# Row transforms on 98 cosine and 98 sine parts, recombined by sum and difference

**Profiler page.** How to read it: one execution, slowest core, us unless ns; L and a number is a source line. 1 busy time by engine, 2 the same in 40 slices (tenths; PEclk the granted TensorE clock), 3 DMA queues, 4 the chain that set the end, 5 groups by cost and what they waited for, 6 DMA issues and landing times. The chain is left out here.

```text
span 171.5 us, 3959 instructions
## 1 busy us (share of the span) xinstructions
PE 154.7 (90%) x1612; PEld 114.0 (66%) x1612; DVE 100.2 (58%) x258; ACT 77.6 (45%) x158; POOL 82.1 (48%) x77
## 2 busy tenths in 40 slices
PE   6799999997965899999998969678999999999892
PEld 2472224686953649867786848457998898589860
DVE  1001564353798700058898979997989514673583
ACT  2023131124069638896541574800999314652510
POOL 8999998880066894050505000401799993000000
PEclk9999999999999699999999999996599999999999
DMA  5999940000000002221112100000000000000037
GB/s 135 306 351 294 231 99 4 0 4 0 0 2 0 2 0 49 51 51 38 40 43 51 46 21 0 4 0 4 2 0 4 0 0 0 4 0 0 0 125 245
DMA packets 9534, 9.45 MB, mean 55 GB/s; under 512 B 2086, under 2 KB 7387, under 8 KB 9516
## 3 DMA queue, kind: packets, MB, share of 16 engines
q1 hardware_dynamic: 8828, 7.86, 17.1%
q10 hardware_dynamic: 688, 1.34, 2.7%
HBM read 6.05 MB, written 1.57 MB: 44 GB/s over the span
## 5 line engine op out<-in xcount | busy, mean ns | idle before, releaser
L490 ACT ACTIVATE vx<-bank 32x384 f32<-32x384 f32 (+6 forms) x46 | 22.7, 502 | 16.0 <-PE bank L677 10.0
L1093 DVE TENSOR_SCALAR arena<-bank,row_bias,parity 128x512 f32<-128x512 f32 x12 | 9.2, 806 | 22.9 <-PE bank L720 17.6
L1194 DVE TENSOR_REDUCE w_row_v<-bank 128x12 f32<-128x384 f32 x16 | 8.8, 550 | 17.8 <-PE bank L869 17.7
L436 POOL TENSOR_TENSOR act_split<-x1t,act_split 97x512 fp32r<-97x512 f32 (+1 forms) x6 | 7.6, 1273 | 14.1 <-ACT act_split L490 13.8
L869 PE MATMUL bank<-kx,arena 128*32 128x256 f32 (+1 forms) x256 | 11.9, 329 | 2.3 <-issue 2.3
L827 PE MATMUL bank<-act_split,table_split 97*128 97x512 f32 (+1 forms) x54 | 13.7, 404 | 0.2 <-POOL act_split L436 0.2
L584 ACT ACTIVATE arena<-arena 128x768 f32<-128x768 f32 x8 | 6.8, 844 | 12.9 <-DVE arena L1196 12.9
L827 PEld LDWEIGHTS bank<-act_split,table_split 97*128 97x128 f32 (+1 forms) x54 | 10.0, 190 | 3.0 <-ACT vx L490 0.4
L869 PEld LDWEIGHTS bank<-kx,arena 128*32 128x32 f32 x256 | 7.5, 109 | 6.6 <-issue 2.9
L846 PE MATMUL bank<-w_v,x1t 97*128 97x192 f32 (+1 forms) x64 | 11.3, 328 | 0.0
L420 POOL TENSOR_TENSOR rstd<-var_eps,power 128x2 f32<-128x2 f32 x8 | 5.6, 695 | 12.0 <-DVE var_eps L1080 11.7
(11 more groups left out here) (132 smaller groups left out, 353.9 us busy)
## 6 DMA issues: line engine op xcount, KB each, us to landing
x_nat<-x_nat_dram SPq DMA_DIRECT2D x4, 384.0 KB, 8.9
kx<-arena SPq DMA_DIRECT2D x48, 32.0 KB, 2.0
out_dram<-arena SPq DMA_DIRECT2D x8, 192.0 KB, 2.0
arena<-x_t_dram ACTq DMA_DIRECT2D x2, 512.0 KB, 7.4
arena<-x_t_dram SPq DMA_DIRECT2D x2, 512.0 KB, 9.4
w_row_qk<-w_row_qk_dram ACTq DMA_DIRECT2D x1, 288.0 KB, 7.3
w_qk<-w_qk_dram SPq DMA_DIRECT2D x1, 288.0 KB
mix_in<-mix_in_dram SPq DMA_DIRECT2D x1, 224.0 KB, 7.9
```

The source lines that it names most:

```text
L436: o = pool.tensor_tensor(x_split[k, 1, ct, :], x1t[k, ct, n], x_split[k, 0, ct, :], ALU.subtract)
L490: return act.activation(o, i, ACT.Copy)
L1093: o = dve.tensor_scalar(r["k"][:, p, par, :], pb[(2 * p + 1) % 6][:, :], row_bias[:, PAIRS + p:PAIRS + p + 1], parity[:, par:par + 1], ALU ...
L1194: dve.tensor_reduce(cmax[:, t, :], sc, AX.X, ALU.max).then_inc(cmax_dve, 1)
```

**Starting point.**

- time, median of 3 runs: 172.8 us (172.41 to 173.35)
- the profiled execution: 173.29 us, with a span of 171.5 us
- TensorE matmul busy: 154.7 us (90% of the span)
- TensorE weight load busy: 114.0 us (66%)
- VectorE busy: 100.2 us (58%)
- ScalarE busy: 77.6 us (45%)
- GpSimd busy: 82.1 us (48%)

**Reference program.**

```python
def _dht(x):
    f = jnp.fft.fftn(x)                 # here over 32 rows, 64 columns and 192 channels
    return f.real + f.imag
X_k = _dht(xf).reshape(B, H, W, nb, bs)              # nb = 8 blocks of bs = 24 channels
X_nk = jnp.roll(jnp.flip(xf, axis=(1, 2)), shift=(1, 1), axis=(1, 2)).reshape(B, H, W, nb, bs)
a, an = X_k[:, r0:r1, :kept], X_nk[:, r0:r1, :kept]  # 17 of the 64 columns are kept
o1_k, o1_nk = relu(...), relu(...)                   # block products of a and an with w1, plus b1
o2_k = ...                                           # block products with w2, plus b2
o2_nk = ...
s = o2_k + o2_nk
s = jnp.sign(s) * jnp.maximum(jnp.abs(s) - 0.01, 0.0)
full = zeros.at[:, r0:r1, :kept].set(s)
out = _dht(full) / full.size + x
```

**Change tried.** The row transforms work on the channel frequencies as they leave the channel transform, 98 of them (0 to 48, and 48 to 96), with the cosine and the sine part in separate PSUM banks. The evictions of the channel transforms become one instruction each. After the forward row transform ACT copies the sine bank into a tile, and DVE writes the four quarters as sums and differences of the cosine bank and that tile. The upper quarters then lie in mirrored order, for which the first mixing's weights are laid out anew. After the inverse row transform the same is done with 98 partitions, and the eviction of the transposes (`side`) puts the upper half into its order.

```diff
 EPS = 1e-5
 SPARSITY = 0.01
 CQ = C // 4
+EDGE = CQ + 1
+HALF = 2 * EDGE
 QSTEP = 64
...
 
-    gamma = 2 * np.pi * np.outer(np.arange(C), np.arange(HALF)) / C
...
-                   [("st", [2, NF]), ("p2", [2, C]), ("uv", [2, 2 * NF])])
+                   [("st", [2, NF]), ("p2", [2, HALF]), ("uv", [2, 2 * NF])])
         f3 = carve(x1t[:, :, :].rearrange("p a n -> p (a n)"), [("uvt", [S // 2, C])])
         a_an = f1["a_an"]
+        sine = f1["y1"][:, 0, :]
 
         def uv_at(ct, k0, n):
 
-            return f2["uv"][0:CH, ct, :].rearrange("p (h k) -> p k h", h=S)[:, k0:k0 + n, :]
+            return f2["uv"][0:HALF, ct, :].rearrange("p (h k) -> p h k", h=S)[:, :, k0:k0 + n]
+
+        def sine_at(k0, n):
+
+            return sine[0:HALF, S * k0:S * (k0 + n)].rearrange("p (h k) -> p h k", h=S)
 
 
...
-            src = lpb[CF_BANK[i]][0:m, 0:n * 2 * HALF].rearrange("p (g w k) -> p g w k", g=n, w=2)
-            dst = f1["p"][0:m, 2 * i:2 * i + n].rearrange("p g w (t q) c -> p g w t q c", q=2)[:, :, :, :, ::-1, 0:CQ]
-            lower = (src[:, :, :, 0:CH].rearrange("p g w (q c) -> p (g w) q c", q=2),
-                     dst[:, :, :, 0].rearrange("p g w q c -> p (g w) q c"))
-            mirrored = [(src[:, :, w, HALF - 1:0:-1].rearrange("p g (q c) -> p g q c", q=2), dst[:, :, w, 1])
-                        for w in range(2)]
-            return [lower] + mirrored
+            src = lpb[CF_BANK[i]][0:m, 0:n * 2 * HALF].rearrange("p (x c) -> p x c", c=EDGE)
+            dst = f1["p"][0:m, 2 * i:2 * i + n].rearrange("p g w (q c) -> p (g w q) c", q=2)[:, :, 0:EDGE]
+            return src, dst
 
...
             dst = p2_split[:, part, 2 * i:2 * i + 2] if i < 2 else f2["p2"][0:m].unsqueeze(1)
-            return [(src, dst[:, :, :, 0:HALF])] + [(src[:, :, w, HALF - 2:0:-1], dst[:, :, w, HALF:C]) for w in range(2)]
+            return src, dst
+
+        def side(j, odd):
+
+
+            src = lpb[2 * j + odd][0:4 * KW, 0:4 * HALF].rearrange("p (g q c) -> p g q c", g=4, q=2)
+            at = slice(0, CH) if odd == 0 else slice(C - 1, CH - 1, -1)
+            dst = f3["uvt"][0:4 * KW, 4 * j:4 * j + 4, at].rearrange("p g (q c) -> p g q c", q=2)
+            return src[:, :, :, odd:odd + CQ], dst
 
 
...
             pool.memset(z2[:, :, :, CQ:QSTEP], 0.0).then_inc(z2_zero, 1)
             pool.wait_ge(z2_zero, 1)
             pool.wait_ge(cs_mm, 4 * NCH)
-            pool.memset(f1["p"][:, :, :, :, CQ:QSTEP], 0.0).then_inc(p_zero, 1)
+            pool.memset(a_an[32:QSTEP, 1, :], 0.0).then_inc(p_zero, 1)
             pool.wait_ge(p_zero, 1)
+            pool.memset(f1["p"][:, :, :, EDGE:QSTEP], 0.0).then_inc(p_zero, 1)
+            pool.wait_ge(p_zero, 2)
...
             for i in range(0, 5, 2):
                 act.wait_ge(cf_mm, i + 1)
                 n, m = (2, 128) if i < 4 else (1, 64)
-                (lower, to_lower), (cosm, to_cosm), (sinm, to_sinm) = spectrum(i, n, m)
-                copy(to_lower, lower)
-                copy(to_cosm, cosm)
-                act.activation(to_sinm, sinm, ACT.Copy, scale=-1.0).then_inc(cf_act, 1)
+                src, dst = spectrum(i, n, m)
+                copy(dst, src).then_inc(cf_act, 1)
 
             for h in range(2):
-                act.wait_ge(hf_mm, 2 * h + 1)
-                for rows, qt in ((slice(0, QSTEP), 1), (slice(QSTEP, CG), 0)):
-                    o = copy(a_an[rows, qt, PART[h]], lpb[HF_BANK[h][0]][rows, 0:PART[h].stop - PART[h].start])
-                o.then_inc(hf_act, 1)
+                act.wait_ge(hf_mm, h + 1)
+                copy(sine[0:CG + 1, PART[h]], lpb[HF_BANK[h][1]][0:CG + 1, 0:PART[h].stop - PART[h].start]).then_inc(hf_act, 1)
             def first_mixing_out(i):
...
                 act.wait_ge(ci_mm, i + 1)
-                (lower, to_lower), (cosm, to_cosm), (sinm, to_sinm) = inverse_spectrum(i, 0)
-                copy(to_lower, lower)
-                copy(to_cosm, cosm)
-                act.activation(to_sinm, sinm, ACT.Copy, scale=-1.0).then_inc(ci_act, 1)
-
-            for j in range(2):
-                act.wait_ge(hi_mm, 3 * j + 1)
-                copy(uv_at(0, 16 * j, 16), lpb[HI_BANK[0][j]][0:CH, :].rearrange("p (k h) -> p k h", h=S)).then_inc(hi_act, 1)
-
-            for j in range(0, 8, 2):
-                act.wait_ge(ut_mm, j + 1)
-                copy(f3["uvt"][0:4 * KW, 2 * j:2 * j + 2, :],
-                     lpb[j][0:4 * KW, 0:2 * C].rearrange("p (g c) -> p g c", g=2)).then_inc(ut_act, 1)
+                src, dst = inverse_spectrum(i, 0)
+                copy(dst, src).then_inc(ci_act, 1)
+
+            for i, (k0, n, bank) in enumerate(((0, 16, lpb[HI_BANK[1][0]][:, :]), (32, 2, lpb[7][:, 64:128]),
+                                               (16, 16, lpb[HI_BANK[1][1]][:, :]))):
+                act.wait_ge(hi_mm if n == 2 else hi_sine, i + 1)
+                copy(sine_at(k0, n), bank[0:HALF].rearrange("p (k h) -> p h k", h=S)).then_inc(hi_act, 1)
+
+            for j, ready in enumerate((1, 2, 5, 7)):
+                act.wait_ge(ut_mm, ready)
+                src, dst = side(j, 0)
+                copy(dst, src).then_inc(ut_act, 1)
 
         @block.tensor
...
                 n = 64 * (g - 4 * h)
-                for ct in range(2):
-                    for w, tab in enumerate((h_fwd_cos, h_fwd_sin)):
-                        mm = pe.matmul(lpb[HF_BANK[h][ct]][0:CG, n:n + m // 2],
-                                       f1["p"][0:m, g, w, 2 * ct:2 * ct + 2, :].rearrange("p q c -> p (q c)")[:, 0:CG],
-                                       tab[0:m, 0:m // 2], start=(w == 0), stop=(w == 1))
-                    if g in (3, 8):
-                        mm.then_inc(hf_mm, 1)
+                for w, tab in enumerate((h_fwd_cos, h_fwd_sin)):
+                    mm = pe.matmul(lpb[HF_BANK[h][w]][0:CG + 1, n:n + m // 2], f1["p"][0:m, g, w, 0:CG + 1],
+                                   tab[0:m, 0:m // 2], start=True, stop=True)
+                if g in (3, 8):
+                    mm.then_inc(hf_mm, 1)
             def first_mixing(i):
 
                 h, qt = MIX[i]
                 n = PART[h].stop - PART[h].start
-                pe.wait_ge(hf_dve if qt >= 2 else hf_act, h + 1)
+                pe.wait_ge(hf_dve, 4 * h + qt + 1)
                 if i >= 6:
                     pe.wait_ge(m1_dve if qt % 2 else m1_act, 1)
-                pe.matmul(lpb[MIX_BANK[i]][0:CG, 0:n], mix1[:, qt, :], a_an[0:CG, qt, PART[h]],
+                kk = CG + 1 if qt in (1, 2) else CG
+                pe.matmul(lpb[MIX_BANK[i]][0:CG, 0:n], mix1[0:kk, qt, :], a_an[0:kk, qt, PART[h]],
                           start=True, stop=True).then_inc(m1_mm, 1)
 
             def second_mixing(i):
...
             pe.wait_ge(m2_act, 4)
-            def hartley_h(k, ct, parts, first, last):
+            def hartley_h(k, w, parts, first, last):
 
                 for x, h in parts:
-                    for w in range(2):
-                        mm = pe.matmul(lpb[HI_BANK[ct][k // 2]][0:CH, (k % 2) * 256:(k % 2 + 1) * 256],
-                                       p2_split[:, x, k, w, ct * CH:(ct + 1) * CH], h_inv_split[:, h, w, :],
-                                       start=first and (h, w) == (1, 0), stop=last and w == 1)
+                    mm = pe.matmul(lpb[HI_BANK[w][k // 2]][0:HALF, (k % 2) * 256:(k % 2 + 1) * 256],
+                                   p2_split[:, x, k, w, :], h_inv_split[:, h, w, :],
+                                   start=first and h == 1, stop=last and x == 1)
                 return mm
 
             for k in (0, 1, NK5 - 1, 2, 3):
                 pe.wait_ge(ci_act, k // 2 + 1)
                 if k == NK5 - 1:
                     m = NF % 128
-                    for ct in range(2):
-                        for w, tab in enumerate((h_inv_cos, h_inv_sin)):
-                            mm = pe.matmul(lpb[7][0:CH, ct * 2 * m:(ct + 1) * 2 * m],
-                                           f2["p2"][0:m, w, ct * CH:(ct + 1) * CH], tab[0:m, 0:2 * m],
-                                           start=(w == 0), stop=(w == 1))
-                    mm.then_inc(hi_mm, 1)
+                    for w, tab, ready in ((1, h_inv_sin, hi_sine), (0, h_inv_cos, hi_mm)):
+                        pe.matmul(lpb[7][0:HALF, w * 2 * m:(w + 1) * 2 * m], f2["p2"][0:m, w, :],
+                                  tab[0:m, 0:2 * m], start=True, stop=True).then_inc(ready, 1)
                 elif k < 3:
-                    for ct in range(2):
-                        hartley_h(k, ct, ((0, 1), (0, 0)), True, False)
+                    for w in range(2):
+                        hartley_h(k, w, ((0, 1), (0, 0)), True, False)
                     pe.wait_ge(ci_dve, k // 2 + 1)
-                    for ct in range(2):
-                        mm = hartley_h(k, ct, ((1, 0),), False, True)
+                    for w, ready in ((1, hi_sine), (0, hi_mm)):
+                        mm = hartley_h(k, w, ((1, 0),), False, True)
```

(180 more changed lines are left out.)

**Predicted.** From 118 us on the kernel was taken as a chain of TensorE stages with few gaps. 172.8 - 3.65 + 0.3 - 3.05 + 1.1 + 0.1 = 167.6 us, in a range of 166.4 to 169.4.

**After the run.** Faster: a run takes 3.2% less time than it did.

The changed kernel takes 166.93 us (median of 4, 165.50 to 168.42) against 172.61 us for the kernel before on the same chip. The ratio is 0.9682, with a 95% interval of 0.9628 to 0.9737. Of 172.61 us that is about 5.5 us saved (4.5 to 6.4). Executions more than 1.5% above the fastest of the same kernel are left out of the ratios, though they stand in the medians. The profiled execution took 166.44 us with a span of 164.6 us.

The account below looks back on a forecast made before the run.

Parts of the forecast that it names:

- The forward row transform: TensorE's 36 calls in 7.33 us, 0.204 us each, become 18 of the same moving width: about 3.65 us go.
- The four sums a half on DVE: Behind the forward row transform, after an ACT copy; DVE's first mixing eviction starts just as TensorE wants it: 0.3 us charged.
- the bound of 490: Each copy or sum behind the forward row transform takes at most about 0.49 us, from the 112x264 eviction.
- The inverse row transform: TensorE's 6.1 us, from 153.09 to the end of the 2.29 us at 156.90, is halved: 3.05 us go.
- the gap ahead of the transposes: After the last inverse row matmul, transposes start about 2.3 us later instead of 1.2: 1.1 us given back.
- later waits: Among the transposes, waits for the differences cost 0.1 us.
- The pieces of the 2.3: Behind the inverse row transform, 0.85 us for a copy and 0.8 us for a sum of 98x512.
- The surcharge for reading PSUM with a step: In the copy and sum estimates behind the inverse row transform: small, as 264 elements at 488 ns show it.
- The alternative named: Strided reads cost as much as strided writes (1123 ns for 96x512), so DVE alone sets the gap: 168.9 us.
- The one-instruction evictions behind the channel transforms: Evictions behind the channel transforms, claimed to be hidden already; no time was credited.
- The rival of a lower clock after the longer idle time: The longer idle stretch lowers the granted clock, last 8 us at half speed: about 175 us; slower given 0.03.

**Why the prediction was right, and which of its sizes were off.**

The time forecast was 167.6 us, in a range of 166.4 to 169.4; measured were 166.93. The mechanism forecast, fewer TensorE calls less some waiting for the sums, is what the traces show. The main cause of the saving is that TensorE, which bounds the spectral part, makes half the matmul calls in the two row transforms: the stretch from the first row transform to the inverse column transform fell from 27.53 to 21.55 us, and with the calls of the forward transform made twice in the changed kernel it was 3.57 us longer, with those of the inverse 2.84 us.

- The forward row transform was to lose 3.65 us by halving its calls at 0.204 us each. Measured: 7.33 to 3.82 us, 3.51 less. The Trainium skill ("TensorE: Matmul & The Clock Gate", section "LDWEIGHTS (loading the stationary operand)") says that a weight load's time goes by its columns, not by the rows contracted. The trace agrees: loads took 178 ns with 113 columns from 128 rows and 176 from 64 rows, 163 with 98 columns, and 113 with 68. So the 113th column adds next to nothing to what dropping calls saves. The 0.14 us missing were never paid by the call: within the stage the calls follow each other every 0.197 us before and 0.198 after, and about 0.25 us beside them is paid once in either kernel, of which the forecast's 0.204 us a call counted half as saved.
- The four sums a half on DVE were charged 0.3 us. Measured: 0.01 us; both mixings take 6.18 us for 6.17. The forecast had DVE free just as TensorE wants its first mixing eviction. The sums took 416 to 458 ns rather than the bound of 490, and DVE began that eviction at 140.88 us, 0.7 us before TensorE's second mixing at 141.57, which did not wait for it.
- The inverse row transform was to lose 3.05 us. TensorE's own time fell by 3.12, from 6.86 to 3.74 us. The forecast took 6.1 us for its length from the chain, which leaves TensorE at the matmul that released the eviction; the six last instructions of 24 are not in it.
- The step most off was the gap ahead of the transposes: the forecast had it grow by 1.1 us, from 1.2 to 2.3, and charged another 0.1 us for later waits. TensorE's idle time was 0.51 us before and is 1.13 us after, so 0.62 us was given back, and the transposes took 2.88 us in both kernels. The 1.2 was the chain's piece again; counted by the chain's pieces, the transform went from 6.10 to 3.34 us and the gap from 1.21 to 1.47, which comes to the same 2.50 us saved. The pieces of the 2.3 were priced too high: a copy of 98x512 takes 0.60 us, not 0.85, and a sum 0.69 us, not 0.8. DVE, which the forecast had still busy with the first bank, had been idle for 0.29 us when its last sums began. The surcharge for reading PSUM with a step, taken from one small eviction, isn't there for these shapes: ACT's stepped 98x512 copy took 598 ns, and its contiguous 128x512 one 596.
- The alternative named, that strided reads cost as much as strided writes (168.9 us), didn't come about. Durations of that size came with strided writes: with the sums walked in the order of before, whose writes (and reads of the sine tile) are strided, a sum took 1.12 us and TensorE idled 2.34 us before the transposes.
- The one-instruction evictions behind the channel transforms were called hidden, and they are: cut into three pieces again, they left the stretch at 21.54 us.
- The rival of a lower clock after the longer idle time didn't happen in the changed kernel: the granted clock was full from 148.7 to 161 us. It was seen once, in the profiled run with the sums in the old order: the clock was at half for about 3.4 us behind an idle time of 2.34 us and the transposes took 1.66 us more. The forecast's 8 us at half speed were not seen.

The forecast's terms sum to a saving of 5.2 us, and the stretch shrank by 5.98: the forward part was sized 0.15 us too small and the inverse part 0.65. That the medians came nearer to the forecast (5.7 us apart) is luck, as they carry the scatter ahead of the row transforms. The new order of the copies gives 0.43 us in the kernel before. Made twice in the changed kernel, the two sets of calls cost 3.57 and 2.84 us. If these add up, which no run shows, that is 6.41 us, 0.43 more than the 5.98: the recombination, net of the better order, would cost about 0.4 us. That the two 0.43 agree is chance.

What stays open is why the stages ahead of the row transforms vary. In the eight profiles the row transform started between 132.76 and 135.75 us, and two profiles of the identical changed kernel differ there by 1.6 us. Most of this scatter is already there when the last 28 transposes of the attention part start, between 114.42 and 117.03 us, and its cause isn't known. From there to the row transform it took 18.3 to 19.4 us, and there the clock has a part. With the evictions of the channel transforms cut into three pieces the clock stayed at 1.00 over that time and the column transform took 7.39 us; in the changed kernel it fell to 0.50 during that transform, which then took 8.47 us. In the kernel before, the clock was at half for the transposes, which took 4.74 us, where they take 2.53 at full clock. But at full clock TensorE then waited 1.5 us for ACT, so little was gained.

**What to carry to other kernels.**

Where two real tables are applied to a cosine and a sine part and only the sum is kept, keeping the parts apart halves the calls, and a sum and a difference on another engine stand for them; look whether that engine is idle just then. When the medians scatter by 1% or more, judge such a change by the stretch between two fixed points of the chain, which repeated to 0.01 us here (21.55, 21.54 and 21.54 us). When sizing a stage, take TensorE's end from the timeline, since the chain leaves it at whichever matmul released the next engine.

**What the runs showed of the hardware.**

- Writing with a stride was dear, reading PSUM with a stride was not. Writing 512 numbers of 4 bytes 136 bytes apart, while PSUM is read in order, took 1123 ns on ACT and 1119 on DVE. Writing them in runs of 16 while PSUM is read with a step of 128 bytes took 600 and 689 ns, with nothing else changed but two small copies beside them. In-order copies of 512 numbers from PSUM took 596 ns on ACT (128 partitions) and 682 on DVE (64 partitions). The Trainium skill ("SBUF — State Buffer", section "Door 1: The DMA port swizzle (why `[64,N]` ≈ `[32,N]`)") says that SBUF has lines of 16 bytes and that each access that goes to a new line pays. The writes agree with it, at 1.6 to 1.9 times the time.
- In one run TensorE's clock fell behind a wait of 2.34 us. That was with the old order of the sums in the changed kernel; DVE was busy all through the wait, and the transposes behind it took 4.54 us instead of 2.88. The windows of that run (from and to, length, then busy us and count of PE, PEld, DVE, ACT and POOL, granted clock, DMA share, GB/s):

```profile
152.00:155.00 3.00, 1.27 (x11) 1.04 (x9) 2.72 (x5) 1.27 (x3) 0.00 (x0) 1.00 0.00 0
155.00:157.00 2.00, 1.39 (x9) 1.39 (x10) 1.53 (x2) 0.49 (x1) 0.00 (x0) 0.67 0.00 0
157.00:159.00 2.00, 2.00 (x14) 2.00 (x13) 1.09 (x2) 0.49 (x1) 0.00 (x0) 0.50 0.00 0
159.00:162.00 3.00, 3.00 (x20) 2.21 (x19) 2.18 (x5) 0.97 (x2) 0.00 (x0) 0.99 0.00 0
```

  The granted clock went from 1.00 to 0.50, that is from 2.4 to 1.2 GHz. This is one trace. With 1.13 us of idle time in the changed kernel the clock stayed at 1.00.
- The length of the last wait alone doesn't tell whether the clock falls. In the changed kernel's first profile TensorE waited 1.51 us for ACT until 119.56 us, and the clock was down by 120.5:

```profile
119.00:121.00 2.00, 1.34 (x8) 1.20 (x9) 1.93 (x16) 2.00 (x6) 1.38 (x2) 0.85 0.02 4
121.00:123.00 2.00, 2.00 (x13) 2.00 (x12) 1.89 (x15) 1.95 (x6) 1.56 (x3) 0.50 0.00 0
```

  With the evictions cut into three pieces the same wait was 1.52 us, and the clock stayed at 1.00. In the kernel before it fell between 116.5 and 117 us, and from 114 us on TensorE had waited no longer than 0.92 us at a time.
